# Cross-attention values as 64-row products, with 128-row work gathered into three visits per pair

## What was changed

The cross values become 64-row products: the two halves of each key tile go side by side, each into its own accumulator bank (the second was one of the two maxima banks). ScalarE copies the first bank out and VectorE adds the second to it. The padding rows of the last tile are zeroed. The maxima of the two heads share the one bank that is left, head 1 first, head 0 after the first value product; VectorE reads them one at a time between its low parts. Keys, queries, outputs and context are gathered at the ends of steps 1, 3 and 5 (with z and context also at 0, 2 and 6 of two pairs per batch); keys alternate between two banks. The products of a step are issued in the order in which each row half gets to them. The diff, cut to its core:

```diff
-        q_bank = {SELF: mx_ps[1], CROSS: m_ps}
+        q_bank = {SELF: mx_ps[1], CROSS: o_ps[:, SQ:2 * SQ]}
         z_bank = {SELF: mx_ps[0], CROSS: o_ps}
         FIRST_Q = (mx_ps[1], o_ps, m_ps, u_ps)
         FIRST_CT = (mx_ps[0], mx_ps[1], u_ps, mx_ps[0])
         FIRST_K = (m_ps, u_ps)
+        mx_bank = mx_ps[0]
+        u_banks = (u_ps, mx_ps[1])
+        k_bank = (m_ps, o_ps)
...
+        LEAD_ROUNDS = 4
+        PV_STEPS = {SELF: 1, CROSS: 2}
...
-        K_STEPS = {0: 0, 2: 1, 4: 2, 5: 3}
...
+                    ("mx", (0, 4)), ("mx", (0, 5)), ("k", (1, 0)), ("mx", (0, 6)), ("q", 1), ("k", (1, 1)),
+                    ("mx", (1, 0)), ("mx", (1, 1)), ("k", (1, 2)), ("mx", (1, 2)), ("mx", (1, 3)), ("k", (1, 3)), ("q", 2)]
+        def round_of(pr, step, last):
+            nxt, r = (pr.next(1, last), step + LEAD_ROUNDS) if step < 3 else (pr.next(2, last), step - 3)
+            return (nxt, r) if nxt else None
         def middle(pr, step, last):
+            two, three = pr.next(2, last), pr.next(3, last)
             found = []
-            two, three = pr.next(2, last), pr.next(3, last)
...
+            if step == 1 and two:
+                found += [("k", (two, 0)), ("k", (two, 1))]
+            if step == 3 and not is_first(pr):
                 found.append(("out", None))
-            if three and step == Q_STEP:
+            if step == 5 and two:
+                found += [("k", (two, 2)), ("k", (two, 3))]
+            if step == 5 and three:
                 found.append(("q", three))
-            if not last and pr.hp == 5:
-                if step == 3:
+            if pr.hp == 5 and not last:
+                if step == 0:
                     found.append(("z", None))
                 if step == 6:
-                    found.append(("ct", 0))
-            if not last and pr.hp == 6 and step in (0, 3, 4):
-                found.append(("ct", (0, 3, 4).index(step) + 1))
+                    found += [("ct", 0), ("ct", 1)]
+            if pr.hp == 6 and not last and step == 2:
+                found += [("ct", 2), ("ct", 3)]
             return found
+        def middle_before(pr, step, last):
+            if step:
+                return middle(pr, step - 1, last)
+            return [("ct", 0), ("ct", 1)] if pr.hp == 6 and not last else []
+        def in_turn(first, second):
+            at, starts = [0, 0], []
+            for half, units in enumerate((first, second)):
+                for what, j, columns in units:
+                    starts.append((at[half], half, what, j))
+                    at[half] += columns
+            return [x[1:] for x in sorted(starts, key=lambda x: x[:2])]
+        def step_order(ahead, own, with_round):
+            def products(h):
+                return ([("shift", h, ahead * SQ)] if ahead else []) + [("score", j, SQ) for j in range(3 * ahead)]
+            vals = [("value", j, W) for j in range(3 * own)]
+            top = [("max", 0, W)] if with_round else []
+            return in_turn(products(0) + vals[:1] + top + vals[1:], top + products(1) + vals)
...
+            g.memset(cn_hi[64:P, :, CT - 1, :].bitcast(F32), 0.0).then_inc(ones_set, 1)
+            g.memset(cn_lo[64:P, :, CT - 1, :].bitcast(F32), 0.0).then_inc(ones_set, 1)
+            pool.wait_ge(ones_set, 8)
+            g.memset(cn_hi[64:sh.CLAST, :, CT - 1, DC:DC + 2].bitcast(F32), 1.0).then_inc(ones_set, 1)
...
                 def u_copy(g, k):
-                    act.wait_ge(s["pv_done"], (g + 1) * st.ng)
+                    act.wait_ge(s["pv_done"], (g + 1) * st.ng * PV_STEPS[st])
                     act.wait_ge(s["out_ready"], count(g - 1))
-                    copy(u_sb[0:st.drows, k, :], u_ps[0:st.drows, :]).then_inc(s["u_copied"], 1)
+                    copy(u_sb[0:st.drows, k, :], u_ps[0:st.drows, :]).then_inc(s["u_copied" if st is SELF else "u_half"], 1)
...
                     for g in range(st.ng):
                         if g == 0 and not is_first(pr):
                             u_copy(pr.g - 1, (pr.hp - 1) % 2)
-                        if g == OUT_STEP + 1 and not is_first(pr):
-                            scale_out(s, pr.g - 1)
                         one, two = group_ahead(st, pr, g, 1, last), group_ahead(st, pr, g, 2, last)
                         if one:
                             exponentials(*one, 1)
-                        if two:
-                            exponentials(*two, 0)
-                        for what, arg in middle(pr, g, last):
+                        for what, arg in middle_before(pr, g, last):
                             if what == "k":
-                                keys(*arg)
+                                if arg[1] == 3 and pr.next(3, last):
+                                    act.wait_ge(s["q_ready"], pr.g + 4)
+                                keys(*arg, k_bank[arg[1] % 2])
                             if what == "q":
                                 queries(st, arg)
                             if what == "z":
                                 z_parts(st, pr.b + 1, (pr.bs + 1) % 2)
                             if what == "ct":
-                                context_group(pr.b + 1, arg, o_ps)
+                                context_group(pr.b + 1, arg, k_bank[arg % 2])
+                            if what == "out":
+                                scale_out(s, pr.g - 1)
+                        if two:
+                            exponentials(*two, 0)
...
-            def round_max(pr, r):
+            def round_read(pr, r, h):
                 s, k = S["cross"], pr.hp % NQ
-                if r == 0:
+                if r == 0 and h == 1:
                     dve.wait_ge(s["mrow_in"][k], count(pr.g // NQ * 64))
-                for h in range(PAIR):
...
+                dve.wait_ge(s["mx_ready"], mx_count(CROSS, pr, r) + 2 - h)
+                if r < 6:
+                    x, c = r // 2, r % 2
+                    v.tensor_reduce(mxp[:, k, QT * h + c, x:x + 1], mx_bank[:, 0:KW[x]],
+                                    AX.X, ALU.max).then_inc(s["mx_read"], 1)
+                else:
+                    src = mx_bank[:, 0:QT * KW[3]].rearrange("p (c k) -> p c k", c=QT)
...
+                def u_add(g, k):
+                    dve.wait_ge(s["u_half"], g + 1)
+                    v.tensor_tensor(out=u_sb[0:st.drows, k, :], in0=u_banks[1][0:st.drows, :], in1=u_sb[0:st.drows, k, :],
+                                    op=ALU.add).then_inc(s["u_copied"], 1)
                 def body_cross(pr, last):
                     for g in range(st.ng):
-                        before, after = rounds(pr, g, last)
...
+                        rnd, one = round_of(pr, g, last), group_ahead(st, pr, g, 1, last)
+                        before = middle_before(pr, g, last)
+                        if ("out", None) in before:
+                            denominators(st, pr.g - 1)
                         if one:
                             low_part(*one, 0)
+                        if g == 0 and not is_first(pr):
+                            u_add(pr.g - 1, (pr.hp - 1) % 2)
+                        if rnd:
+                            round_read(*rnd, 1)
+                        if one:
                             low_part(*one, 1)
-                        for x in after:
-                            round_max(*x)
-                        for what, arg in middle(pr, g, last):
+                        if rnd:
+                            round_read(*rnd, 0)
+                        for what, arg in before:
                             if what == "k":
-                                keys(*arg)
+                                if arg[1] == 3 and pr.next(3, last):
+                                    dve.wait_ge(s["qhi_done"], pr.g + 4)
+                                keys(*arg, k_bank[arg[1] % 2])
                             if what == "q":
                                 queries(st, arg)
                             if what == "z":
                                 z_parts(st, pr.b + 1, (pr.bs + 1) % 2)
                             if what == "ct":
-                                context_group(pr.b + 1, arg, o_ps)
-                            if what == "out":
-                                denominators(st, pr.g - 1)
+                                context_group(pr.b + 1, arg, k_bank[arg % 2])
...
-            def round_maxima(pr, r):
-                s, k = S["cross"], pr.hp % NQ
+            def round_maxima(pr, r, h):
+                s, k, half = S["cross"], pr.hp % NQ, ROW_HALF[h]
                 x = min(r // 2, 3)
                 if r == 0:
                     pe.wait_ge(s["qhi_done"], pr.g + 1)
                 if r % 2 == 0:
                     pe.wait_ge(khi_done, 4 * pr.g + x + 1)
-                pe.wait_ge(s["mx_read"], count(mx_count(CROSS, pr, r)))
+                pe.wait_ge(s["mx_read"], count(mx_count(CROSS, pr, r) + 1 - h))
                 for c in ((r % 2,) if r < 6 else range(QT)):
```

(140 more changed lines are left out.)

55 lines of the change are left out of this document (17 added, 38 removed), and 2 rows, old and new, of the table nxt.

## The computation

```python
def _attention(x, cond, wq, wk, wv, wo, bo):
    q = (x @ wq).reshape(B, Sq, N_HEADS, D_HEAD)
    k = (cond @ wk).reshape(B, Sk, N_HEADS, D_HEAD)
    v = (cond @ wv).reshape(B, Sk, N_HEADS, D_HEAD)
    attn = jax.nn.softmax(jnp.einsum('bqhd,bkhd->bhqk', q, k) * D_HEAD ** (-0.5), axis=-1)
    out = jnp.einsum('bhqk,bkhd->bqhd', attn, v).reshape(B, Sq, N_HEADS * D_HEAD)
    return out @ wo + bo
x = _attention(h1, h1, wq1, wk1, wv1, wo1, bo1) + x          # h1, h2, h3: layer norms of x
x = _attention(h2, cond, wq2, wk2, wv2, wo2, bo2) + x
a, gate = jnp.split(h3 @ w_ff1 + b_ff1, 2, axis=-1)
x = a * gelu(gate) @ w_ff2 + b_ff2 + x
```

## Where the time went without the edit

| what | before |
|---|---|
| median of 3 runs | 1998.55 us (1996.64 to 2000.11) |
| profiled execution, its own time | 1998.5 us |
| span of the profile | 1996.7 us |
| mean granted TensorE clock | 0.979 |
| TensorE busy | 1892.8 us (95%), 13800 products |
| VectorE busy | 1583.3 us (79%) |
| ScalarE busy | 1403.0 us (70%) |
| chain that ended last | TensorE 75%, ScalarE 9%, VectorE 7%, issue 5% |

### Profiler output for the unedited kernel

How to read it: one execution, slowest core, us unless ns; L and a number is a source line. 1 busy time by engine, 2 the same in 40 slices (tenths; PEclk the granted TensorE clock), 3 DMA queues, 4 the chain that set the end, 5 groups by cost and what they waited for, 6 DMA issues and landing times.

```text
span 1996.7 us, 42371 instructions
## 1 busy us (share of the span) xinstructions
PE 1892.8 (95%) x13800; PEld 1385.1 (69%) x13800; DVE 1583.3 (79%) x3091; ACT 1403.0 (70%) x3165; POOL 291.3 (15%) x330
## 2 busy tenths in 40 slices
PE   6999999799999999999899999998999999999998
PEld 5888888567667666666666666676667666767766
DVE  5877876588878887888788878886888788878875
ACT  4888888367677766776677767676777676767773
POOL 1343434200100010111011100100010001000011
PEclk8999999699999999999999999999999999999999
DMA  4000000100000000000000000000000000000000
GB/s 117 2 2 1 0 0 1 29 1 1 1 14 1 2 1 14 2 1 1 15 1 2 1 14 2 2 1 15 2 2 1 14 1 1 2 1 1 1 1 22
DMA packets 97048, 14.79 MB, mean 7 GB/s; under 512 B 88976, under 2 KB 96016, under 8 KB 96848
## 3 DMA queue, kind: packets, MB, share of 16 engines
q1 hardware_dynamic: 94240, 11.90, 4.1%
q10 hardware_dynamic: 2608, 0.34, 0.1%
HBM read 10.89 MB, written 1.05 MB: 6 GB/s over the span
## 4 chain that ended last, share of the span: by engine, by line
PE 75%; ACT 9%; DVE 7%; issue 5%; POOL 3%; DMA 0%; ACTq 0%; SPq 0%; DVEq 0%; POOLq 0%
PE bank L1115 16%; PE bank L1286 14%; PE bank L1117 13%; PE bank L1116 12%; PE bank L1279 9%; PE bank L1243 5%; PE bank L1187 4%; DVE mxp L924 3%; ACT p L652 3%; ACT p_hi L653 2%; ACT o_sb L609 2%; DVE p_lo L942 2%; POOL o_sum L521 1%; POOL o_sum L523 1%; DVE kt_lo L901 1%
## 5 line engine op out<-in xcount | busy, mean ns | idle before, releaser
L652 ACT ACTIVATE p<-bank 128x512 f32<-128x512 f32 (+1 forms) x1024 | 594.3, 580 | 364.0 <-PE bank L1286 300.5
L942 DVE TENSOR_TENSOR p_lo<-p,p_hi 128x512 fp32r<-128x512 f32 (+1 forms) x1024 | 704.9, 713 | 152.6 <-ACT p_hi L653 144.2
L653 ACT ACTIVATE p_hi<-bank 128x512 fp32r<-128x512 f32 (+1 forms) x1024 | 598.7, 585 | 0.0
L924 DVE TENSOR_REDUCE mxp<-bank 128x1 f32<-128x512 f32 x768 | 492.5, 682 | 88.5 <-PE bank L1243 87.7
L1115 PE MATMUL bank<-p_hi,cn_hi 128*97 128x512 f32 (+1 forms) x832 | 347.0, 417 | 0.0
L1117 PE MATMUL bank<-p_hi,cn_lo 128*97 128x512 f32 (+1 forms) x832 | 331.5, 398 | 0.0
L1116 PE MATMUL bank<-p_lo,cn_hi 128*97 128x512 f32 (+1 forms) x832 | 330.7, 397 | 0.0
L1279 PE MATMUL bank<-mrow,one_row 64*128 64x512 f32 (+1 forms) x1024 | 246.0, 475 | 36.2 <-ACT p_hi L653 32.9
L521 POOL TENSOR_TENSOR o_sum<-o_sb,o_sum 128x256 f32<-128x256 f32 x112 | 94.9, 847 | 1213.7 <-ACT o_sb L609 1213.7
L1279 PEld LDWEIGHTS bank<-mrow,one_row 64*128 64x128 f32 (+1 forms) x1024 | 94.8, 179 | 218.3 <-issue 123.4
L1286 PE MATMUL bank<-q_hi,kt_lo 64*128 64x256 f32 (+1 forms) x1664 | 238.7, 280 | 4.4 <-issue 4.4
(11 more groups left out here) (124 smaller groups left out, 2633.5 us busy)
## 6 DMA issues: line engine op xcount, KB each, us to landing
mrow<-negm SPq DMA_DIRECT2D x512, 0.5 KB, 2.0
craw<-in_ctx SPq DMA_DIRECT2D x8, 576.0 KB
raw<-in_L_xattn_wq SPq DMA_DIRECT2D x2, 512.0 KB, 4.7
wo<-in_L_xattn_wo SPq DMA_DIRECT2D x2, 512.0 KB, 8.4
out<-xs SPq DMA_DIRECT2D x4, 256.0 KB, 2.3
xs<-in_x SPq DMA_DIRECT2D x1, 896.0 KB, 15.2
raw<-in_L_xattn_wk SPq DMA_DIRECT2D x1, 512.0 KB, 5.5
raw<-in_L_xattn_wv SPq DMA_DIRECT2D x1, 512.0 KB, 6.9
```

Source lines behind the costliest of these rows:

```text
L652: nc.scalar.activation(p_32[0:kr, k, 0:cols], bank[0:kr, 0:cols], ACT.Exp, scale=SCALE)
L653: nc.scalar.activation(p_hi[0:kr, n, h, 0:cols], bank[0:kr, 0:cols], ACT.Exp, scale=SCALE).then_inc(s["exp_done"], 1)
L924: v.tensor_reduce(mxp[:, k, QT * h + c, x:x + 1], mx_ps[h][:, 0:KW[x]], AX.X, ALU.max).then_inc(s["mx_read"], 1)
L942: v.tensor_tensor(out=p_lo[0:kr, n, h, 0:cols], in0=p_32[0:kr, k, 0:cols], in1=p_hi[0:kr, n, h, 0:cols].bitcast(F32), op=ALU.subtract).the ...
```

## A guess before measuring

TensorE was taken to set the pace in the cross stage. Waits of about 3.5 us per pair less 1.6 saved gave +1.9, or 122 us, taken as 90: 2090 us predicted, range 1950 to 2170.

## Timing with the edit

Slower: a run takes 9.5% more time than it did.

The changed kernel took 2189.06 us (median of 4 runs, 2185.45 to 2193.51) against 1999.24 us (the three runs of the table and a fourth): a ratio of 1.0953, 95% interval 1.0927 to 1.0979. That is 190 us more, 2.97 us if it is spread over the 64 pairs.

A forecast was written before the change was run, and what follows sets the result against it.

The forecast's parts named there:

- VectorE's four operations: Cross-stage step: low part, read, low part, read between two maxima writes, 0.60 to 0.64 us each, 2.4 against some 2.5 on TensorE.
- the visits leave it idle: In the visits to 128-row work VectorE idles waiting for maxima and can't use the time; no separate size given.
- 3.5 us per pair: Cross stage: TensorE's added waits for VectorE, together about 3.5 us per pair, before taking off the 1.6 saved.
- The two places named: Waits for VectorE after the visit with two keys (0.75 us) and at the end of a pair (about 2.6 us).
- after the keys: After the visit with two keys VectorE has 1.2 us more work, counted as 0.75 us of wait.
- The end of the pair: Two keys, a query part and the value halves' sum, with one tile left for TensorE: about 2.6 us of wait.
- 1.6 us per pair saved on changes of form: Cross stage: 64-row values leave three visits to 128-row work instead of seven; 4 x 0.4 us saved, alone -102 us.
- products and columns stay: Cross stage: beside the 1.6 us per pair saved on changes of form, TensorE's products and columns were to remain.
- that fits alone: VectorE's four operations, 2.4 us, fit TensorE's some 2.5 us, but not with what VectorE is given in between.
- Some will be hidden by the score banks ahead, so I take 90: Of the 122 us loss, some was to be hidden by score banks ahead; 90 us was taken.
- The sum came to 122 us: Waits of about 3.5 us per pair less 1.6 saved: +1.9 per pair, or 122 us over the 64 pairs.
- The other side: VectorE catches up in the visits, waits under 0.5 us per pair, 70 us gained: 1930 us; chance of faster 0.26.

## Review

### Why the prediction was right in direction and wrong in size

**The main cause** of the 190 us is that TensorE waits for VectorE: at the one maxima bank, in the middle of its steps, while VectorE works off what the 128-row visits left it, and at the start of a pair for the sum of the value halves. With head 0's maxima left out of TensorE's list and VectorE's work kept, the kernel took 2071.66 us instead of 2189.06, 117 us less. With TensorE's list kept and VectorE's low parts of keys and queries cut to 2 columns it took 2083.25, 106 less. The two are views of one wait, not sums: both together, and without the sum of the value halves, 1973.06, 216 less.

**Right: slower, by waits for VectorE.** The prediction said that VectorE's four operations between two writes of the bank (2.4 us) fit a step, but not with what it is given in between; that the visits leave it idle; and that this costs 3.5 us per pair. In the plain pair from 1132.86 to 1158.85 us of the changed kernel each wait is the distance between two starts less the distance in a step without a recorded wait: 0.73 in step 3 (0.89 less 0.16), 0.74 in step 4 (0.90 less 0.16), and in step 0 1.3 for the sum, 0.4 and 0.15 for the maxima before and after it: 3.3 us. The two places named were right, but only the first in size (0.75 after the keys, measured 0.73). The end of the pair was put at 2.6 and measured 1.86, and step 4 with its 0.74 was missed: VectorE's reciprocals stand at the head of that step and need the outputs that TensorE makes in the visit (1.57 us idle before them), and its low part stands behind them. That the sum comes close, 3.3 for 3.5, is luck: the two errors cancel.

**Wrong: 1.6 us per pair saved on changes of form.** The prediction took four changes between 64 and 128 rows, there and back, off each pair at 0.4 us. The pair grew by 2.96 us (25.99 against 23.03), so with 3.3 of waits only some 0.4 were saved, and 1.2 us x 64 = 77 us of the sum did not come. The price itself was roughly right. The rows of the kernel before give 0.17 per change, 0.34 there and back and not 0.4, so 1.4 us; and with head 0's maxima and the sum left out and the low parts cut, one step with 64-row values was 0.26 to 0.49 us shorter than with 128-row values.

What failed is "products and columns stay", that is, that the steps simply get shorter by that price. The columns stayed, but products went from 13800 to 16296, and head 0's maxima now stand between two value products and start when VectorE's read of head 1's has ended (0.05 or 0.06 us after it for 237 of the 263 between 500 and 1700 us), and the starts behind them are 0.31 us apart (1144.40 to 1144.71) and not 0.23. The prediction counted such a wait only where VectorE has extra work ("that fits alone"); in step 5 VectorE had been idle, yet from head 1's maxima to the end of their read (1143.20 to 1144.34) 1.14 us passed, about as long as TensorE has other products up to there (a shift, six scores and a value product, 1.15 us at 0.23 per 512 columns). The cost shows in the stretches between visits, each less its waits. From the visit of step 5 to that of step 1 the changed kernel took 7.9 us (1147.54 to 1157.27, less 1.85), and the kernel without head 0's maxima, the sum and the full low parts 7.3 (1211.55 to 1219.71, less about 0.9). Worked out the same way the two other stretches took 5.5 against 5.3 and 5.1 against 4.9. That is an estimate of 0.9 us per pair, the greater part of the 1.2; how it divides between the late starts and the rest that was left out is not shown.

In that kernel without the three, putting the values back to 128 rows cost 34 us, not 102, since TensorE's waits for the maxima's reads fell from 75.6 to 18.2 us: what TensorE gains, VectorE takes back. The Trainium skill ("TensorEngine Tiling (Array Packing)", Key Properties) says that a change of tiling mode drains TensorE; the 0.31 to 0.32 us after a change against 0.23 agree with that, though 0.31 also follows head 0's maxima, where nothing changes between 64 and 128 rows.

**Wrong: "Some will be hidden by the score banks ahead, so I take 90".** The sum came to 122 us and was cut by 32 with no row behind the cut. No row shows anything hidden: from 1136.56 to 1137.45 and from 1140.83 to 1141.73 no product of either row half started; the values behind the maxima stood still with them. Put together: 90, plus 32 not hidden, plus 77 not saved, less 13 for waits of 3.3 and not 3.5, gives 186; measured, 190. This is no independent check, because the saving was found as what the pair's growth left over: the sum restates 2.96 us x 64 = 189. And that 189 meets 190 is luck in part. From the first to the last value product the stage grew by 174 us, 2.7 per pair, and 15 us lie ahead of it, where the first pairs' maxima queue at the one bank: a term that the prediction put at nothing. With head 0's maxima left out the first value product started at 401.25 us, before at 400.33, in the changed kernel at 415.72. The range ended at 2170, since it allowed for none of these errors.

**The other side** (VectorE catches up in the visits, 1930 us) failed on the first condition: VectorE idles 1.57 to 1.89 us in a visit because its next instruction waits for that visit's outputs or for maxima made after it.

**Open.** Two maxima banks together with the 64-row values were not tried, since all eight banks are in use; so the share of the one bank and that of gathering the visits are not told apart further than by the two runs above. The Trainium skill ("TensorEngine Tiling (Array Packing)", Gotcha 1: PSUM Pressure) says that different row tiles write to different banks. Here the maxima of the two heads, which come from different row halves, do share a bank, but in turn, with VectorE's read between them; no run had two halves write one bank at the same time.

### What to carry to other kernels

Before trading a buffer for a faster form, list what the other engine must do between two uses of the buffer that is left, in its own program order, and compare that with the time between those uses, step by step and not on average: here VectorE was idle a quarter of the time and still set the pace. Gathering one engine's work into few visits gave its neighbour nothing to do in the visit (1.57 to 1.89 us idle) and too much right after. A wait need not be recorded to count: compare the end of the one instruction with the start of the other. And a sum worked out from rows should not be cut by a hoped-for overlap unless a row shows what could run in the wait.

### What was not expected of the hardware

- Taking a wait away moved it: with the sum dropped (2137.91 us, 51 less) TensorE's 55.3 us for it were gone, but its wait for the maxima grew from 109.9 to 154.2; with head 0's maxima, the sum and the full low parts all left out the kernel took 1973.06 us where 1875 was expected.
- Moving two reciprocals (0.24 us the two) behind a low part cost 32 us (2220.80): ScalarE's wait for them grew from 110.2 to 210.1 us, and with it TensorE's for a score bank from 8.0 to 41.5.
- Two 64-row products of 512 columns in the two row halves start as a pair every 0.23 us, as one 128-row product does, although each has its own weights to load (TensorE's instructions went from 13800 to 16296).
